# A down adapter's first factor multiplied beside the base down factor in 320-column products, and two buffers for context and value rows in the second attention

## The chip, the cores and the metric

One core of a Trainium2 chip runs the whole program in one launch. The metric is the device time of a run in microseconds (us); lower is better.

## The reference

Two transformer layers run on x of shape (16, 64, 256), that is 1024 tokens of width D = 256. Each has a gated cross attention and a gated feed-forward network:

```python
x = x + tanh(g_xattn[0]) * L0_xattn(layernorm(x), ctx)   # int8 fake-quantised projections, 16 heads
x = x + tanh(g_ffn[0])   * L0_ffn(layernorm(x))          # 1 of 8 experts, and a shared expert
x = x + tanh(g_xattn[1]) * L1_xattn(layernorm(x), ctx, ctx)  # one head; keys and values: the cached context, then new rows
x = x + tanh(g_ffn[1])   * L1_ffn(layernorm(x))
```

The last network is the one that the change touches most. I = 896, R = 64, E = 8 experts, each token takes 2 of them:

```python
base_g, base_u = x @ base_gate, x @ base_up
for e in range(8):
    g = base_g + x @ gate_A[e] @ gate_B[e] * SCALING
    u = base_u + x @ up_A[e] @ up_B[e] * SCALING
    h = silu(g) * u
    oe = h @ base_down + h @ down_A[e] @ down_B[e] * SCALING
    out += we[e] * oe                  # we[e]: the routing weight, 0 where e is not chosen
```

## The kernel before

Each engine has its own program in one block, and semaphores order them. `Banks` and `Stage` count, for each of the eight PSUM banks, how often it was filled (by TensorE) and emptied (by a reader). `claim` waits until a bank's last content was read, `filled` and `empty` signal, `wait_full` and `wait_emptied` wait.

The order in time is: first attention, first experts (24 tiles of 128 rows), second attention in four pairs of 128-row tiles, then a dense stage that computes `base_g` and `base_u` for all tokens and stores them as `base_rows`, with the routing on VectorE beside it, and at last the second expert stage.

**Second attention.** SyncE loads a pair's context rows (`ctx_in`, L526) and value rows (`v_keys`, L605, L606) into one buffer each, so a pair's load waits until TensorE has used the pair before. `tokens1` on TensorE waits for the load and turns the rows of the next pair behind the scores of this one. POOL loads the factors `gate_B` and `up_B` (L741); ahead of `up_B` it waits for the load of pair 1's context, and after it computes `base_lo` (L747), the low part of the dense factors. VectorE's `factor_parts` (L1862) and ScalarE's `split_factors` (L958) split the adapter factors between the steps of the pairs.

**Precision.** [...] Both factors are split in a high and a low part, and three products are summed: high by high, high by low, low by high. The base down factor is split once: `down_hi` by ScalarE in the dense stage, `down_lo` by POOL (L756).

**Second expert stage.** The 2048 chosen rows are sorted by expert into 23 tiles. TensorE's step for tile d also makes the gate and up products of tile d + 1 and turns the rows of tile d + 2. It goes: gate and up products of d + 1, first half (L1475, L1476); transposes of the hidden rows of d; second half; xa of d + 2; then `ha`, the hidden rows by the adapter's first factor `wdA1` (L1108, seven blocks of 64 columns in float32); 21 products with the base down factor (L1482, 256 columns) into bank 6; and `finish1`, two products of the inner rows with the second factor (L1520, L1521), which add to the same bank. VectorE copies the turned hidden rows out of PSUM (L1993) and makes their low part (L1998); ScalarE makes the high part from that copy. `result1` on ScalarE scales the row by the routing weight (L1053). POOL, for tile t and in this order: `gather_base(t + 2)` (L765), `gather_x(t + 3)` (L761), `hidden1` first half for t + 1 (L780), `add_result(t - 1)`, an indirect DMA that adds rows in DRAM (L772) and waits for all adds before it, and `hidden1` second half.

Of the kernel before, what the change touches and what calls it, by code (L numbers as in the profile page):

```python
# [7 lines left out]
F32 = mybir.dt.float32  # L8
# [3 lines left out]
ALU = mybir.AluOpType  # L12
# [28 lines left out]
class Stage:  # L41
# [22 lines left out]
    def wait_full(self, eng, name, i=0):  # L64
        bank, k = self.count(name, i)
        eng.wait_ge(self.banks.full_sem[bank], k + 1)
# [38 lines left out]
def flamingo_two_layers(nc, x, ctx_tokens, g_xattn, g_ffn, l0x, l0f, l1x, l1f, out):  # L105
# [34 lines left out]
    with ExitStack() as stack:  # L140
# [70 lines left out]
        X = sb("X", [P, NT * D])  # L211
        XN = sb("XN", [P, NT * D])
# [11 lines left out]
        base_hi = early.one_pass("base_hi", [P, KD, 2, F1], at=0)  # L224

# [5 lines left out]
        wdiag = small_rings.carve([P, 2, 2, P])  # L231
        small_rings.next_tenants()
# [14 lines left out]
        v_keys = proj.carve([P, 4, D])  # L247
# [25 lines left out]
        down = Shared("base_down", FB1 * D)  # L273
        base_down = down.carve([P, FB1, D])
        down_lo = down.one_pass("base_down_lo", [P, FB1, D], at=0)
# [25 lines left out]
        ctx_in = rings.carve([P, 2, D])  # L301
        xn = rings.carve([P, 2, D])
# [6 lines left out]
        down_hi = rings.one_pass("base_down_hi", [P, FB1, D])  # L309
        hidT_lo = rings.one_pass("hidT_lo", [P, FB1, P])  # L310
# [18 lines left out]
        hidT = rings0.carve([P, FB1, P])  # L329
# [65 lines left out]
        x_loaded, ctx_loaded, vctx_loaded = sem("x_loaded"), sem("ctx_loaded"), sem("vctx_loaded")  # L395
# [26 lines left out]
        hT_hi_ready, hT_lo_ready = sem("hT_hi_ready"), sem("hT_lo_ready")  # L422
# [48 lines left out]
        def ffn1_step(r, G=True, N=True):  # L471
            g, d, n = r + 1, r, r + 2
            return ([(f"g0_{g}", 0), (f"u0_{g}", 1)] * G + [(f"hT0_{d}", 4), (f"hT1_{d}", 5)] + [(f"xT_{n}", 7)] * N
                    + [(f"g1_{g}", 2), (f"u1_{g}", 3)] * G + [(f"xa_{n}", 7)] * N + [(f"ha_{d}", 4)]
                    + [(f"y_{d}", 6), (f"haT_{d}", 4)] + [(f"xaT_{n}", 7)] * N)
# [3 lines left out]
        ffn1 = banks.stage(ffn1_step(0) + ffn1_step(1), LOOPS1)  # L479
        ffn1_tail = banks.stage(ffn1_step(0) + ffn1_step(1, N=False) + ffn1_step(2, G=False, N=False))  # L480

        ffn1_last = ((0, True, True), (1, True, False), (2, False, False))

        def made(eng, name, tile, stage, i):

            if f"{name}_{tile}" in stage.at:
                stage.wait_emptied(eng, f"{name}_{tile}", i)
            else:
                ffn1.wait_emptied(eng, f"{name}_{tile + 2}", i if stage is ffn1 else LOOPS1, back=1)
# [7 lines left out]
        def in_ffn1(name, t, first):  # L497


            if t < first:  # L500
                return ffn1_head, f"{name}_{t}", 0
            at = t - first
            if at < 2 * LOOPS1:
                return ffn1, f"{name}_{at % 2 + first}", at // 2
            return ffn1_tail, f"{name}_{at - 2 * LOOPS1 + first}", 0


        inputT = [xnT, qT, *(r.rearrange("p a d -> p (a d)").rearrange("p (k t) -> p k t", k=KD) for r in (o_tok, y_tok))]
# [8 lines left out]
        def _(sp):  # L517
# [60 lines left out]

            sp.wait_ge(xn_stored, 16 * QUADS)
# [21 lines left out]
            def load_vctx(i):  # L601

                src = ctx_flat[bass.ds(i * (2 * P), 2 * P), :].rearrange("(a b s) d -> b s a d", a=2, b=2)
                v4 = v_keys[:, :, :].rearrange("p (a b) d -> p a b d", b=2)
                sp.dma_start(v4[S:P, :, 0, :], src[0]).then_inc(vctx_loaded, 16)  # L605
# [1439 lines left out]
```

## Time and profile before

| | us |
|---|---|
| median of 3 runs (lowest, highest) | 617.68 (612.88, 619.72) |
| profiled execution | 611.75 |
| its span | 609.8 |
| TensorE busy | 480.2 (79%) |
| VectorE busy | 321.1 (53%) |
| ScalarE busy | 244.2 (40%) |
| GpSimd (POOL) busy | 200.3 (33%) |

The span runs from the first to the last instruction of the profiled execution; the run's time lies around it. Busy shares are means over stages with different limits, so the parts below read stages. PE is TensorE, DVE VectorE, ACT ScalarE, SP SyncE. In a row, the output stands before the arrow and the inputs behind it, under the names of the memory regions that tiles share ("rings", "early", "proj", "att").

### The profile page before, as it was taken

To read this page: it belongs to the slowest core of one execution; us is meant where nothing else is said; L and a number is where in the kernel's file an instruction comes from. 1 tells how busy PE (TensorE), PEld (TensorE's weight loads), DVE (VectorE), ACT (ScalarE), POOL (GpSimd) and SP (SyncE) were. 2 spreads that over 40 slices of the span, in tenths; PEclk is the share of its full clock that TensorE was granted. 3 is DMA by queue.
4 is the path that set the end of the run, shared out by engine and by line. 5 is a ranking of instruction groups with operands and counts; after the bars stand their busy time and mean duration, and the time that the engine had idled before them with its cause. 6 is when DMAs were issued, how large, how long until landed. Compare 5 with 4: busy or idle time off the path is not lost.

```text
span 609.8 us, 9994 instructions
## 1 busy us (share of the span) xinstructions
PE 480.2 (79%) x2961; PEld 380.7 (62%) x2962; DVE 321.1 (53%) x710; ACT 244.2 (40%) x530; POOL 200.3 (33%) x193
## 2 busy tenths in 40 slices
PE   2598886668879883246985699869999999999982
PEld 2455753564445441235763688749888989888982
DVE  5866668454212223527366349435665656666660
ACT  2645954223222233012341144734455444554540
POOL 5000000014900003306000202146777777777651
PEclk9978999568999997588799689969999999999997
DMA  7980000022994213399410423554555544545513
GB/s 225 364 299 2 17 0 1 0 88 86 322 274 138 69 60 94 95 199 190 85 36 16 139 82 160 197 197 142 151 151 155 141 119 136 154 147 155 146 18 87
DMA packets 39525, 78.30 MB, mean 128 GB/s; under 512 B 4616, under 2 KB 31248, under 8 KB 39440
## 3 DMA queue, kind: packets, MB, share of 16 engines
q0 software_dynamic: 11840, 45.36, 27.2%
q1 hardware_dynamic: 27664, 32.67, 16.1%
q8 instruction: 12, 0.20, 0.1%
q14 instruction: 9, 0.07, 0.0%
HBM read 58.22 MB, written 20.84 MB: 130 GB/s over the span
## 4 chain that ended last, share of the span: by engine, by line
PE 60%; DVE 12%; DMA 10%; ACT 8%; issue 6%; SPq 1%; POOL 1%; POOLq 0%; DVEq 0%; ACTq 0%
PE bank L1108 18%; PE bank L1101 11%; PE bank L1482 9%; PE bank L1280 6%; ACT att L856 5%; DMA rings<-in_ctx 3%; PE bank L1475 3%; PE bank L1476 3%; DMA rings<-expert_inputs 3%; PE bank L1430 2%; PE bank L1431 2%; PE bank L1432 2%; DVE wdB_parts L1862 1%; DVE wB_parts L1862 1%; DMA wealth_bc<-in_L_ffn_expert_wealth 1%
## 5 line engine op out<-in xcount | busy, mean ns | idle before, releaser
L1101 PE MATMUL bank<-ident,rings 128*128 128x128 f32 x174 | 34.8, 312 | 42.9 <-issue 20.2
L780 POOL TENSOR_TENSOR early<-early 128x512 f32<-128x512 f32 (+1 forms) x46 | 52.6, 1145 | 42.2 <-ACT early L1048 42.0
L1979 DVE TENSOR_TENSOR early<-bank,proj 128x512 f32<-128x512 f32 (+1 forms) x92 | 52.8, 615 | 25.7 <-PE bank L1476 22.1
L685 POOL TENSOR_TENSOR rstd<-var_eps,minus_half 128x8 f32<-128x8 f32 x4 | 6.6, 1662 | 171.0 <-DVE var_eps L1624 171.0
L1280 PE MATMUL bank<-region,small_rings 128*128 (+1 forms) x96 | 52.7, 635 | 6.9 <-issue 5.7
L1101 PEld LDWEIGHTS bank<-ident,rings 128*128 128x128 f32 x174 | 23.2, 160 | 47.5 <-issue 35.0
L1101 PEld LDWEIGHTS bank<-ident,early 128*128 128x128 f32 x233 | 29.3, 152 | 32.5 <-issue 23.1
L1482 PE MATMUL bank<-base_down_hi,hidT_hi 128*128 128x256 f32 x161 | 49.2, 306 | 0.0
L1101 PE MATMUL bank<-ident,early 128*128 128x128 f32 x233 | 37.7, 296 | 11.7 <-POOL tile_expert L645 9.1
L772 POOL DMA_INDIRECT sum_rows<-yrow,add_ids x23 | 42.7, 1857 | 10.6 <-ACT yrow L1053 7.3
L1482 PE MATMUL bank<-base_down_hi,hidT_lo 128*128 128x256 f32 x161 | 45.4, 282 | 0.0
L1482 PE MATMUL bank<-base_down_lo,hidT_hi 128*128 128x256 f32 x161 | 45.4, 282 | 0.0
L1048 ACT ACTIVATE early<-early 128x512 f32<-128x512 f32 (+1 forms) x46 | 26.6, 579 | 37.9 <-DVE early L1979 37.9
L1108 PE MATMUL bank<-att,rings 128*128 x322 | 39.6, 275 | 1.9 <-DVE rings L1993 1.9
L824 ACT ACTIVATE proj<-bank 128x512 f32<-128x512 f32 (+3 forms) x48 | 24.6, 538 | 37.7 <-PE bank L1101 26.8
L1475 PE MATMUL bank<-wB_parts,xaT_hi 128*128 x92 | 38.6, 419 | 1.2 <-DVE xaT_lo L1984 1.2
L1108 PEld LDWEIGHTS bank<-att,rings 128*128 128x128 f32 x322 | 37.7, 192 | 2.5 <-issue 2.5
L1476 PE MATMUL bank<-wB_parts,xaT_lo 128*128 x92 | 34.7, 377 | 0.0
L928 ACT ACTIVATE early<-bank 128x256 f32<-128x256 f32 x24 | 9.2, 383 | 58.8 <-PE bank L1280 58.8
L761 POOL DMA_INDIRECT rings<-token_rows,gather_ids x23 | 22.2, 963 | 29.1 <-issue 29.1
L856 ACT ACTIVATE att<-bank,bk_heads,headmask 128x256 f32<-128x256 f32 x64 | 29.6, 620 | 3.8 <-PE bank L1108 3.8
L1998 DVE TENSOR_TENSOR hidT_lo<-rings,hidT_hi 128x512 fp32r<-128x512 f32 (+1 forms) x46 | 27.5, 636 | 6.4 <-ACT hidT_hi L824 6.4
(266 smaller groups left out, 1131.4 us busy)
## 6 DMA issues: line engine op xcount, KB each, us to landing
base_rows<-proj SPq DMA_DIRECT2D x8, 896.0 KB, 3.5
region<-in_L_ffn_gate_B POOLq DMA_DIRECT2D x2, 1792.0 KB, 15.9
region<-in_L_ffn_up_B POOLq DMA_DIRECT2D x2, 1792.0 KB, 15.9
rings<-expert_inputs SPq DMA_DIRECT2D x24, 128.0 KB, 2.1
expert_outputs<-yrow SPq DMA_DIRECT2D x24, 128.0 KB, 1.7
rings<-in_ctx SPq DMA_DIRECT2D x8, 256.0 KB, 3.8
expert_inputs<-yrow SPq DMA_DIRECT2D x2, 1024.0 KB, 9.3
region<-in_L_ffn_gate_w SPq DMA_DIRECT2D x2, 1024.0 KB, 8.9
```

Source lines behind the costliest of these rows:

```text
L772: pool.indirect_dma_start(sum_rows, bass.IndirectOffsetOnAxis(ap=add_ids[:, t:t + 1], axis=0), yrow[:, t % 2, :], None, compute_op=ALU.add ...
L780: pool.tensor_tensor(hid[:, t % 2, lo:hi], act_g[:, t % 2, lo:hi], hid[:, t % 2, lo:hi], ALU.mult).then_inc(hid1_ready, 1)
L856: ins = act.activation(kT_heads[:, m, :, h, :], psum[5][:, bass.ts(m, 2 * P)].rearrange("p (b s) -> p b s", b=4), ACT.Identity, bias=bk_he ...
L1048: act.activation(act_g[:, g % 2, lo:hi], act_g[:, g % 2, lo:hi], ACT.Silu).then_inc(silu1_ready, 1)
L1101: ins = pe.transpose(out[0:blk.shape[1], at:at + rows], blk, idt[0:rows, 0:rows])
L1108: ins = pe.matmul(out, lhsT, rhs, start=(n == 0), stop=(n == len(pairs) - 1))
L1280: ins = pe.matmul(psum[bank][:, 0:2 * F0], xT[:, s, k, :], wgu0[:, bass.ds(e * (KD * 2 * F0) + k * 2 * F0, 2 * F0)], start=(k == 0), stop= ...
L1475: pe.matmul(out, xaT_hi[:, g % 2, a, :], wB1_r[:, cols], start=True, stop=False)
L1476: stage.filled(pe.matmul(out, xaT_lo[:, g % 2, a, :], wB1_r[:, cols], start=False, stop=True), f"{name}{half}_{g}")
L1482: pe.matmul(psum[6][:, 0:D], h[:, f, :], w[:, f, :], start=(f == 0 and n == 0), stop=False)
L1979: stage.empty(tt(dst[:, g % 2, lo:hi], psum[2 * half + a][:, 0:hi - lo], gu_rows[:, g % 2, a, lo:hi], ALU.add), f"{name}{half}_{g}")
L1998: tt(hidT_lo[:, lo:hi, :], hidT[:, lo:hi, :], hidT_hi[:, lo:hi, :].bitcast(F32), ALU.subtract).then_inc(hT_lo_ready, 1)
```

## The change

**Expert stage.** The adapter's first factor of a tile's expert now lies beside the base down factor, so that one product of 320 columns makes both: 64 columns of `ha` and 256 of the base result. There are two places for it, left of the base factor for even tiles and right of it for odd ones. ScalarE (`factor_high`) and VectorE (`factor_low`) split the next tile's factor in every step; both read the tile's expert into a register. The separate `ha` product goes. The inner rows of tile d are turned and multiplied in the step of tile d + 1 (f = d - 1 in the code), into bank 5, and VectorE's new `result1` adds them to the row that ScalarE wrote from the base part. The high and low parts of the hidden rows are made from PSUM, without the copy in between. `add_result` waits for `result1`, and POOL's order is both halves of `hidden1`, then `add_result(t - 1)`. `down_lo` now lies where X and XN were, so POOL makes it behind the first two `gather_base`.

**Second attention.** Context and value rows have two buffers each. Context of pairs 0 and 1 and values of pair 0 are loaded at the start of the first expert stage, values of pair 1 at its end, later ones when their buffer is free. POOL no longer waits for a context load ahead of `up_B`. TensorE's loop over the pairs is written out.

```diff
+        DW = D + 2 * R
+        x_and_xn = Shared("x_and_xn", 2 * NT * D)
+        down_lo = x_and_xn.one_pass("base_down_lo", [P, FB1, DW], at=0)
+        v_keys = [proj.carve([P, 4, D]), v_keys_1]
+        ctx1_in = [ctx_in, ctx_in_1]
-        down_hi = rings.one_pass("base_down_hi", [P, FB1, D])
+        down_hi = rings.one_pass("base_down_hi", [P, FB1, DW])
...
             load(1, 1)
+            load_ctx1(0)
+            load_vctx(0)
+            weights1.wait_full(sp, "l1T3")
+            load_ctx1(1)
...
-            load_ctx(0)
-            load_vctx(0)
-            with sp.Fori(0, QUADS - 1) as i:
-                attn1_head.wait_full(sp, "ctxT", i)
-                load_ctx(i + 1)
-                attn1.wait_full(sp, "o", i)
-                load_vctx(i + 1)
+            load_vctx(1)
+            for pair in range(QUADS - 2):
+                stage, i = of_pair(pair)
+                stage.wait_full(sp, "ctxT", i)
+                load_ctx1(pair + 2)
+                attn1.wait_full(sp, "o", pair)
+                load_vctx(pair + 2)
...
-                if a == 1:
-                    pool.wait_ge(ctx_loaded, 16 * (QUADS + 2))
...
-            pool.wait_ge(down_hi_ready, 1)
-            pool.tensor_tensor(down_lo[:, :, :], base_down[:, :, :], down_hi[:, :, :].bitcast(F32), ALU.subtract).then_inc(down_lo_ready, 1)
...
             gather_base(1)
+            pool.wait_ge(y_added, 16 * 2)
+            input1.wait_full(pool, f"xnT{QUADS - 1}")
+            pool.wait_ge(down_hi_ready, 1)
+            pool.tensor_tensor(down_lo[:, :, R:R + D], base_down[:, :, :], down_hi[:, :, R:R + D].bitcast(F32), ALU.subtract
+                               ).then_inc(down_lo_ready, 1)
...
                 if t + 1 < TILES1:
                     hidden1(t + 1, 0)
+                    hidden1(t + 1, 1)
                 if t > 0:
                     add_result(t - 1)
-                if t + 1 < TILES1:
-                    hidden1(t + 1, 1)
```

On ScalarE:

```diff
+            def inner_rows(stage, i, f, t):
+                of_tile(Stage.wait_full, act, "y", f, stage, i)
+                at = (f % 2) * (R + D)
+                act.activation(ha[:, f % 2, :].rearrange("p (c r) -> p c r", c=2),
+                               psum[6][:, at:at + R].rearrange("p (c r) -> p c r", c=1).broadcast_to([P, 2, R]),
+                               ACT.Copy, scale=LORA).then_inc(ha_copied, 1)
+                act.wait_ge(y_added, t * 16 + 16)
+                ins = act.activation(yrow[:, f % 2, :], psum[6][:, R:R + D], ACT.Identity, scale=slot_w[:, bass.ds(t, 1)])
+                ffn1.empty(ins, "y_1")
+            def factor_high(g, t):
+                e = act.value_load(tile_expert[0:1, bass.ds(t + TILES0, 1)], min_val=0, max_val=E - 1)
+                at = (g % 2) * (R + D)
+                copy(down_hi[:, :, at:at + R], wdA1[:, bass.ds(e * (FB1 * R), FB1 * R)].rearrange("p (f r) -> p f r", f=FB1)
+                     ).then_inc(wdA_hi_ready, 1)
```

On TensorE; the lines from `stage.claim` on are the end of its step:

```diff
-                stage.filled(product(psum[4][:, 0:R], [(hidT[:, f, :], wdA1[:, bass.ds(expert(d) * (FB1 * R) + f * R, R)])
-                                                       for f in range(FB1)]), f"ha_{d}")
+            def down1(blocks, s):
+                at = s * R
                 for f in blocks:
+                    for h, w in ((hidT_hi, down_hi), (hidT_hi, down_lo), (hidT_lo, down_hi)):
+                        ins = pe.matmul(psum[6][:, at:at + R + D], h[:, f, :], w[:, f, at:at + R + D],
+                                        start=(f == 0 and w is down_hi and h is hidT_hi), stop=(f == FB1 - 1 and h is hidT_lo))
...
+                stage.claim(pe, f"y_{d}", i)
+                pe.wait_ge(wdA_lo_ready, t + 1)
+                stage.wait_emptied(pe, f"hT0_{d}", i)
+                down1(range(4), s)
+                if done:
+                    inner_rows(stage, i, f, t - 1)
+                if N:
+                    next_xaT(stage, i, n)
+                stage.wait_emptied(pe, f"hT1_{d}", i)
+                stage.filled(down1(range(4, FB1), s), f"y_{d}")
+                if done:
+                    finish1(stage, i, f, expert)
```

On VectorE; the last lines are the end of its step:

```diff
+            def factor_low(g, t):
+                e = dve.value_load(tile_expert[0:1, bass.ds(t + TILES0, 1)], min_val=0, max_val=E - 1)
+                at = (g % 2) * (R + D)
+                dve.wait_ge(wdA_hi_ready, t + 1)
+                tt(down_lo[:, :, at:at + R], wdA1[:, bass.ds(e * (FB1 * R), FB1 * R)].rearrange("p (f r) -> p f r", f=FB1),
+                   down_hi[:, :, at:at + R].bitcast(F32), ALU.subtract).then_inc(wdA_lo_ready, 1)
+            def result1(stage, i, f, t):
+                stage.wait_full(dve, f"yb_{f}", i)
+                stage.empty(stt(yrow[:, f % 2, :], psum[5][:, 0:D], slot_w[:, bass.ds(t, 1)], yrow[:, f % 2, :], ALU.mult, ALU.add),
+                            f"yb_{f}")
...
+                if done:
+                    inner_low(stage, i, f, t - 1)
+                if N:
+                    next_xaT(stage, i, n, t + 3)
+                if done:
+                    if G:
+                        factor_low(g, t + 1)
+                    result1(stage, i, f, t - 1)
```

## Rows read from the trace of the kernel before

**Rows 1.** Stages: PE, PEld, DVE, ACT, POOL busy us; granted clock; DMA share; GB/s.
```profile
233.00:290.00 57.00, 21.99 (x116) 17.53 (x116) 27.16 (x47) 12.25 (x18) 20.20 (x15) 0.71 0.68 153
...
420.00:570.00 150.00, 149.51 (x1109) 135.22 (x1110) 94.62 (x183) 74.52 (x182) 110.37 (x91) 1.00 0.52 144
```

**Rows 2.** Chain of waits in the second attention: start us, us, what.
```profile
257.20 17.17 DMA rings<-in_ctx
...
278.32 6.91 DVE wdB_parts L1862
...
294.42 2.59 PE bank L1108 x32
```

**Rows 3.** Timeline of the second attention: start us, us, engine, line [idle before].
```profile
253.64 1.59 POOL L741 DMA_DIRECT2D region<-in_L_ffn_gate_B  x2
...
265.47 0.43 DVE L1838 TENSOR_SCALAR rings<-XN 128x512 f32<-128x512 f32 x1
...
274.65 0.69 POOL L741 DMA_DIRECT2D region<-in_L_ffn_up_B  x1 [19.42 <-DMA rings<-in_ctx]
...
276.21 7.92 POOL L747 TENSOR_TENSOR base_lo<-att,base_hi 128x1792 fp32r<-128x1792 f32 x2
```

**Rows 4.** Timeline of POOL and VectorE in the dense stage.
```profile
366.88 4.11 POOL L756 TENSOR_TENSOR base_down_lo<-base_down,base_down_hi 128x1792 fp32r<-128x1792 f32 x1 [23.28 <-ACT base_down_hi L824]
367.67 3.46 DVE L1784 TENSOR_TENSOR route_tmp<-route_tmp,chosen 128x128 f32<-128x128 f32 x1
```

**Rows 5.** Chain of waits, one product in two tile steps, 18 apart.
```profile
421.92 2.21 PE bank L1108 x18
...
570.53 2.22 PE bank L1108 x18
```

**Rows 6.** Timeline of TensorE in the dense stage.
```profile
373.81 0.50 PE L1430 MATMUL bank<-base_hi,xT_hi 128*128 128x512 f32 x1 [0.58 <-DVE xT_lo L1905]
```

**Rows 7.** Timeline of TensorE in one tile step.
```profile
462.60 0.33 PE L1476 MATMUL bank<-wB_parts,xaT_lo 128*128 x1
...
462.77 0.34 PE L1475 MATMUL bank<-wB_parts,xaT_hi 128*128 x1
...
463.81 1.72 PE L1108 MATMUL bank<-att,rings 128*128 x14
...
465.33 0.36 PE L1482 MATMUL bank<-base_down_hi,hidT_hi 128*128 128x256 f32 x1
...
466.72 0.28 PE L1482 MATMUL bank<-base_down_hi,hidT_lo 128*128 128x256 f32 x1
```

**Rows 8.** Timeline of POOL in the same tile step.
```profile
462.43 1.29 POOL L780 TENSOR_TENSOR early<-early 128x512 f32<-128x512 f32 x1 [1.36 <-ACT early L1048]
...
463.87 1.89 POOL L772 DMA_INDIRECT sum_rows<-yrow,add_ids  x1
...
465.92 1.00 POOL L780 TENSOR_TENSOR early<-early 128x384 f32<-128x384 f32 x1 [0.16 <-ACT early L1048]
...
467.08 0.99 POOL L765 DMA_INDIRECT proj<-base_rows,gather_ids  x1 [0.15 <-issue]
...
468.37 0.96 POOL L761 DMA_INDIRECT rings<-token_rows,gather_ids  x1 [0.30 <-issue]
```

**Rows 9.** Groups of instructions by form, VectorE, 420 to 570 us.
```profile
L1998 DVE TENSOR_TENSOR hidT_lo<-rings,hidT_hi 128x384 fp32r<-128x384 f32 x18 | 9.8, 546 | 0.0
...
L1984 DVE TENSOR_TENSOR xaT_lo<-bank,xaT_hi 128x256 fp32r<-128x256 f32 x18 | 7.7, 426 | 0.6
```

**Rows 10.** One tile's instructions, tile_expert: duration ns min/median/max.
```profile
L1274 PEldq TENSOR_LOAD <-tile_expert x46: 297/304/992, 165.8 to 575.7; - x46
```

**Rows 11.** Chain of waits at the expert stage's head and end.
```profile
400.06 5.79 DMA proj<-base_rows,gather_ids
...
592.86 4.42 DMA sum_rows<-yrow,add_ids
```

**Rows 12.** Timeline of POOL at the end.
```profile
599.37 1.57 POOL L772 DMA_INDIRECT sum_rows<-yrow,add_ids  x1 [4.95 <-ACT yrow L1053]
```

More of the change, by code:

```diff
@@ new lines, in next_haT @@
+            def next_haT(stage, i, f):
+                stage.wait_full(act, f"haT_{f}", i)
+                copy(haT_hi[:, f % 2, :], psum[4][:, 0:P]).then_inc(haT_hi_ready, 1)
+            def factor_high(g, t):
[3 more added lines that the diff above has]
+                     ).then_inc(wdA_hi_ready, 1)
@@ L1081, in _ @@
             next_rows(ffn1_head, 0, 1)
+            act.wait_ge(slots_ready, 2)
+            dense1.wait_full(act, f"u1_{NT - 1}")
+            act.wait_ge(parts_ready, PARTS)
+            factor_high(0, 0)
             silu1(ffn1_head, 0, 0, 0)
@@ L1226, in _, with ffn_input @@
             attend0(attn0_tail, 0, False, QUADS - 1)
-            def ffn_input(stage, before, w):
+            def ffn_input(stage, before, w, inputT):
                 def turn(p):
@@ L1412, in _ @@
             values1(attn1_head, 0)
-            with pe.Fori(0, QUADS - 1) as i:
-                attend1(attn1, i, True, i)
+            for pair in range(QUADS - 1):
+                attend1(attn1, pair, True, pair)
             attend1(attn1_tail, 0, False, QUADS - 1)
-            ffn_input(input1, NT, confT)
+            ffn_input(input1, NT, confT, inputT1)
             pe.wait_ge(base_lo_ready, KD)
@@ L1493, in main1 @@
                 for half, blocks in ((0, range(4)), (1, range(4, FB1))):
-                    pe.wait_ge(hid1_ready, (done - 1) * 2 + (2 * d + half + 1))
-                    transposes(stage, f"hT{half}_{d}", i, psum[4 + half], [hid[:, s, bass.ts(f, P)] for f in blocks], ident)
+                    pe.wait_ge(hid1_ready, t * 2 + (half + 1))
+                    transposes(stage, f"hT{half}_{d}", i, psum[4 + half], [hid[:, s, bass.ts(b, P)] for b in blocks], ident)
                 if N:
@@ L1882, in attend1 @@
                 if front:
-                    values1(stage, i)
+                    values1(stage, i, pair + 1)
                 factor_parts(pieces[3:4])
@@ L2009, in _ @@
             next_xaT(ffn1_head, 0, 1, 2)
+            factor_low(1, 1)
+            step1(ffn1_first, 0, 0, 0, 16, done=False)
             with dve.Fori(0, LOOPS1) as i:
-                for r in range(2):
-                    step1(ffn1, i, r, i * 2, i * 16 + (16 if r == 0 else 32))
-            for r, G, N in ffn1_last:
-                step1(ffn1_tail, 0, r, 2 * LOOPS1, 16 * (LOOPS1 + 1) if r == 0 else 16 * (LOOPS1 + 2), G, N)
+                for r in (1, 2):
+                    step1(ffn1, i, r, i * 2 + r, i * 16 + 32)
+            step1(ffn1_tail, 0, 1, 2 * LOOPS1 + 1, 16 * (LOOPS1 + 2), N=False)
+            step1(ffn1_tail, 0, 2, 2 * LOOPS1 + 2, 0, G=False, N=False)
+            inner_low(ffn1_tail, 0, 2, TILES1 - 1)
+            result1(ffn1_tail, 0, 2, TILES1 - 1)
 _INS = {
```

242 lines of the change are left out of this document (123 added, 119 removed).

## The prediction

> **What bounds the kernel now.** I read the stages first: between 420 and 570 us TensorE is busy 149.5 of 150 us at full granted clock, so the second expert stage is bound by TensorE's own work; between 233 and 290 us it is busy 22 of 57, so the start of the second attention is bound by something else [rows 1]. Then the chain of waits. In the attention it names two long pieces: a context load of 17.17 us and a VectorE factor piece of 6.91 us, before the second pair's scores at 294.42 [rows 2]. In the expert stage it repeats one pattern: from the product at 421.92 to the same product 18 tiles later is 148.61 us, or 8.26 us a tile [rows 5]. There are 23 tiles, so this stage decides most.
>
> **Attention: the load.** The load of pair 1's context is issued at 257.20 behind two factor transfers that POOL issued at 253.64, and lands at 274.37 [rows 2, 3]. The change loads it long before, so TensorE turns pair 1's tokens as soon as VectorE has copied them, at 265.5 + 0.43 = 265.9 [rows 3], and not at 274.4. POOL no longer waits for that load either: it issues the second factor's transfers right behind the first, some 17 us before 274.65, and begins base_lo (two instructions, 7.92 us) at 265.9 and not at 276.2 [rows 3]. That matters because the 6.91 us piece on VectorE is no slow piece. It ends at 285.23, 1.1 us after base_lo ends (284.13): VectorE was shut out while POOL worked. Another pair shows the same rule: a VectorE operation on 128x128 elements with both inputs in SBUF starts at 367.67, inside POOL's 4.11 us, and ends at 371.13, 0.14 after POOL's 370.99 [rows 4]. So VectorE waits for base_lo in the changed kernel too, only 10.3 us earlier: -10.3.
>
> What is late next is the load for pair 2. It is issued at about 257 as before's was, now with both factors' transfers in front. Pair 2's tokens are turned behind pair 1's scores, 294.42 + 2.59 - 10.3 = 286.7 [rows 2]. In the rows a load behind one such transfer pair came 274.37 - 253.64 = 20.7 after it began; a second pair, at the same pace of some 16 us (two transfers queued one behind the other; my estimate from that 20.7), puts it at about 290.3, a stall of 3.6. Bounds: 0 (it slips past) to 3.6; I take 3.6, as the 17.17 us row is the nearest. Attention together: -6.7.
>
> The rule of the Trainium skill, "DMA: Bandwidth & Descriptors", section "Queues, rings and completion order", is against this: it says that an engine takes turns between queues packet by packet, so SyncE's load would not sit behind POOL's. By it the sum keeps the whole -10.3. The 17.17 us row speaks against it; it is a rival below.
>
> **Routing.** POOL's down_lo moves out of the dense stage, so the VectorE operation that it held for 3.46 us [rows 4] takes its usual fraction of a microsecond. TensorE works on meanwhile and waited only 0.58 us for VectorE afterwards [rows 6]. Bounds 0 to -3.2; I take -0.5, the wait itself.
>
> **Head of the expert stage.** down_lo (4.1 us) now follows the second gather_base on POOL. The first gather is issued at 400.06 [rows 11], the second some 1.3 later, so POOL is at it from about 402.3 to 406.4. VectorE's first factor_low has both inputs in SBUF, so it is shut out until then and ends near 406.9; the base additions behind it began at 405.85, when the gather landed [rows 11]. Bounds 0 to +1.3; I take +1.0.
>
> **The tile step.** Removed on TensorE: the product with the adapter's first factor, 14 instructions from 463.81 to the next product at 465.33, 1.52 us [rows 7]. Added: 21 products become 320 columns wide and not 256. Twelve at 256 start from 465.33 to 466.72, 0.126 each; two at 384 start 0.17 apart [rows 7]; halfway is 0.15, so 21 x 0.024 = 0.5 (bounds 0 and 21 x 0.044 = 0.9). TensorE's own step becomes 8.26 - 1.52 + 0.5 = 7.24. The loss of VectorE's two copies and the new split in PSUM lie beside TensorE, as does ScalarE's factor_high. The register loads for the expert on ScalarE and VectorE are not in the trace; TensorE's take 0.30 [rows 10]. Bounds 0 to 0.31 each; I take 0, since VectorE is waiting at that point anyway.
>
> But a new ring closes through POOL. Before, the result of tile t was written by ScalarE at the end of its step and POOL's add had the whole next step. Now the result is finished one step later, by VectorE (result1), and VectorE reaches it behind factor_low. POOL's queue is in order: add_result, gather_base, gather_x, hidden1 twice. So a late result delays the next tile's hidden1; and factor_low, with two SBUF inputs, is shut out while hidden1 runs. Laid out from result1's end, POOL has 0.15 + 1.89 (add) + 0.15 + 0.99 + 0.30 + 0.96 + 0.15 + 1.29 + 1.00 = 6.88 us until hidden1's second half ends [rows 8] (0.15 and 0.30 are its idle times there). In a step of 7.24 hidden1 would thus end just when factor_low wants to begin or after it, as its expert's split and the turned rows of the next tile come late in the step. Then factor_low: by the 0.14 us for 128 columns after the shut-out ended [rows 4], 448 columns take 0.49 (unhindered at most 0.64, scaled from 0.546 for 384 [rows 9]). Then result1, 256 wide from PSUM: 0.43, by the nearest row [rows 9]. The ring is 6.88 + 0.49 + 0.43 = **7.80 us**, over TensorE's 7.24. Bounds: 7.24 (they miss each other) and 8.1 (0.64, and one more idle time). I take 7.80: POOL's five instructions leave no other place for hidden1. Gain 21 x (8.26 - 7.80) = -9.7. The last tile has no successor and is free of the ring: 1.52 - 0.5 = -1.0.
>
> [...]
>
> **Tail.** Before, the second-last add was issued at 592.86 and landed 4.42 later, before the last was issued at 599.37 [rows 11, 12]. After, the second-last result appears only at the end of the last step, where before the last one did; the last add waits for that landing (each add waits for all before it). The last tile's longer chain (copy, transpose, split, product, addition) runs inside that wait. +4.4, less some 0.2 as one step's end is shorter: +4.2.
>
> **Sum.** -6.7 - 0.5 + 1.0 - 9.7 - 1.0 + 4.2 = -12.7 us. Against the profiled execution (609.8 span, 611.75 in all) that is 599.1. The median of the three runs shown is 5.9 above it; against 617.68 the time is **605**.
>
> **Rivals.**
> - *No collision.* factor_low slips in ahead of hidden1 and the step is TensorE's 7.24: 21 x 1.02 = -21.4 in place of -9.7, sum -24.4, 593. For: VectorE has idle time in a step. Against: the order of POOL's queue.
> - *Taking turns.* The load for pair 2 is not held up, the page's rule above: 3.6 more, 601. Against: 17.17 us.
> - *The ring eats nearly all.* Step 8.1 to 8.2, sum about -6 to -4, 611 to 613: the change would do what it says on TensorE, and the time wouldn't follow.
> - *Slower: the gather in the ring.* gather_base now follows the add directly and late in the step, so from a result to the one two tiles on: add 1.89, waits 0.25, landing L, then VectorE's step of 7.8 up to the result. Two steps must hold this. At L = 5.8 [rows 11] it is 15.7, 7.87 a step, a tie. It decides from L = 6.6, where the step is 8.26. If the gather's data queued behind the add's (L = 8), the step would be 8.97: +14.9 in place of -9.7, sum +11.9, 630. Against: the 5.8 was measured with a second gather behind it, and the engines had time to spare.
>
> **How the numbers follow.** Forecast 0.47, no collision 0.20, taking turns 0.14, ring eats all 0.12, slower 0.07. The range reaches from no collision with both loads quick (590) to the ring at 8.2 (614). A measurement of this kernel can tell about 1% from no change, here 6 us: faster by more (under 611.5) holds the first three and a little of the fourth, 0.81; within it 0.12; slower 0.07.
>
> **What would show it.** The step in the chain of waits: 7.8, with idle time on TensorE before the product of the next rows (att with small_rings), and factor_low's duration on VectorE well over 0.64, ending 0.5 behind hidden1. No ha product in the step. A pair 1 turn at 266 and one wait for a context load near 287. Two sum_rows adds 4.4 apart at the end. A step near 7.25 or near 8.3 would make me wrong; so would base additions that wait for the gather.

## The result and the profile after

The changed kernel takes 596.28 us (median of 4 runs, 593.32 to 600.07); before, on the same chip, 616.65 (4 runs). The ratio is 0.968, 95% interval 0.959 to 0.976: faster, by some 20 us. Of all runs below, two slow ones (583.98 us of four_edits, 949.69 of the kernel before) are in the medians but not in the ratios. The profiled execution took 594.93 (span 592.9) against 611.75 (609.8), 16.9 us less. By stage, from landmarks in the two traces:

| from, to | before | after | difference | forecast |
|---|---|---|---|---|
| start to the third rstd on POOL (252.00, 251.24) | 252.00 | 251.24 | -0.8 | 0 |
| to the fourth rstd: the second attention | 85.35 | 76.11 | -9.2 | -6.7 |
| to tile 0's first base down product: dense, routing, head | 78.19 | 77.02 | -1.2 | +0.5 |
| to tile 21's first base down product: 21 steps | 173.18 (8.25 each) | 163.37 (7.78 each) | -9.8 | -9.7 |
| to the end | 21.08 | 25.16 | +4.1 | +3.2 |

The second attention, in the timeline (start us, us, engine, line, operation), where [rows 2, 3] showed the late load and base_lo at 276.21:

```profile
254.46 1.39 POOL L765 DMA_DIRECT2D region<-in_L_ffn_up_B  x2
...
256.27 0.41 SPq L596 DMA_DIRECT2D rings<-in_ctx  x1
...
265.50 7.89 POOL L771 TENSOR_TENSOR base_lo<-att,base_hi 128x1792 fp32r<-128x1792 f32 x2 [9.64 <-DVE rings L1896]
265.90 3.58 DVE L1928 TENSOR_SCALAR nmax<-nmax 128x2 f32<-128x2 f32 x1
...
272.44 2.04 DVE L1920 SCALAR_TENSOR_TENSOR wdB_parts<-att,below,rings 128x1024 fp32r<-128x1024 f32 x1 [0.82 <-ACT rings L984]
...
283.17 1.05 PE L1161 MATMUL bank<-turned,rings 128*64 128x64 f32 x21 [0.94 <-DVE x_and_xn L1948]
```

base_lo starts 10.7 us earlier and the second pair's scores come at 283.17, 11.3 earlier than the 294.42 of [rows 2]. No wait for a context load is left. Something else stands there: a tensor_scalar of 128x2 elements takes 3.58 us beside base_lo, and took 0.17 before. The transfers of this stretch (KB each, median us from issue to landing; of the two gate_B transfers one landed after 11.6 us and one after 21.0, of the two up_B after 29.0 and 37.7):

```profile
region<-in_L_ffn_gate_B POOLq DMA_DIRECT2D x2, 1792.0 KB, 16.3
region<-in_L_ffn_up_B POOLq DMA_DIRECT2D x2, 1792.0 KB, 33.3
rings<-in_ctx SPq DMA_DIRECT2D x1, 256.0 KB, 17.9
```

The load of the third pair's context, issued behind both transfer pairs, lands 17.9 us later, at 274.1: half a microsecond ahead of the last gate_B transfer and 19 us ahead of the last up_B one.

One step of the tile loop in the timeline, where [rows 7, 8] showed one of before. The first two lines are the end of the step ahead of it:

```profile
452.26 2.26 POOL L802 TENSOR_TENSOR early<-early 128x512 f32<-128x512 f32 x2
...
454.20 0.81 DVE L2050 TENSOR_TENSOR base_down_lo<-att,base_down_hi 128x448 fp32r<-128x448 f32 x1 [0.45 <-issue]
...
455.59 1.29 DVE L2037 TENSOR_TENSOR early<-bank,proj 128x512 f32<-128x512 f32 x2 [0.18 <-DMA proj<-base_rows,gather_ids]
...
456.31 0.63 ACT L1074 ACTIVATE early<-early 128x512 f32<-128x512 f32 x1 [1.41 <-DVE early L2037]
...
457.33 0.38 ACT L850 ACTIVATE small_rings<-bank 128x256 f32<-128x256 f32 x1
...
457.97 0.71 PE L1161 MATMUL bank<-att,small_rings 128*128 x4 [0.50 <-ACT small_rings L850]
...
458.43 0.39 PE L1537 MATMUL bank<-base_down_hi,hidT_hi 128*128 128x320 f32 x1
...
459.88 2.25 POOL L802 TENSOR_TENSOR early<-early 128x512 f32<-128x512 f32 x2
...
462.18 0.62 DVE L2050 TENSOR_TENSOR base_down_lo<-att,base_down_hi 128x448 fp32r<-128x448 f32 x1 [0.54 <-issue]
...
462.72 0.48 DVE L2059 SCALAR_TENSOR_TENSOR yrow<-bank,slot_w,yrow 128x256 f32<-128x256 f32 x1
...
463.48 1.61 POOL L794 DMA_INDIRECT sum_rows<-yrow,add_ids  x1 [1.35 <-DVE yrow L2059]
...
465.39 0.98 POOL L787 DMA_INDIRECT proj<-base_rows,gather_ids  x1 [0.30 <-issue]
```

Read it from 455.59 on as a chain: base adds, SiLU, copy of the turned rows, the adapter's product (TensorE waits 0.50 for the copy), the base down products, factor_low, result1, the add, the base gather. The gather's landing releases base adds again. The chain of waits names that landing in one step of two (start us, us, what):

```profile
449.99 5.48 DMA proj<-base_rows,gather_ids
...
465.39 5.94 DMA proj<-base_rows,gather_ids
```

By groups from 404 to 568 us (last columns: busy us, mean ns of one; idle time ahead of them and what ended it):

```profile
L2037 DVE TENSOR_TENSOR early<-bank,proj 128x512 f32<-128x512 f32 x42 | 27.0, 685 | 5.1 <-DMA proj<-base_rows,gather_ids 3.9 <-PE bank L1529 1.0
...
L2050 DVE TENSOR_TENSOR base_down_lo<-att,base_down_hi 128x448 fp32r<-128x448 f32 x20 | 13.9, 693 | 9.8 <-issue 9.8
```

and for GpSimd's add

```profile
L794 POOL DMA_INDIRECT sum_rows<-yrow,add_ids x20 | 32.3, 1613 | 30.7 <-DVE yrow L2059 30.7
```

GpSimd waits for result1 for 1.5 us in each step. The forecast ring has some 1.1 of that in it (factor_low's 0.49, result1's 0.43, an idle time of 0.15), so the wait alone refutes nothing; factor_low tells the two apart. Its median is 0.626 us, its mean 0.693. Between the adds at 432.29 and 565.52 lie 17 distances. In six of them factor_low is shut out, as at 454.20 above: it takes 0.76 to 0.90 us and ends 0.5 behind hidden1 (454.52), and the adds lie 7.61 or 7.62 apart. In the other eleven, as at 462.18, it is free, and the adds lie 7.72 to 8.32 apart. Ahead of each factor_low stand 0.49 us that the profile gives to nothing, where VectorE loads the expert's register. At the end, the last two adds, which answer to [rows 11, 12]:

```profile
577.99 1.57 POOL L794 DMA_INDIRECT sum_rows<-yrow,add_ids  x1 [4.11 <-DVE yrow L2059]
582.61 1.55 POOL L794 DMA_INDIRECT sum_rows<-yrow,add_ids  x1 [3.05 <-DMA sum_rows<-yrow,add_ids]
```

The last add now waits for the landing of the one before it.

### The profile page after: what moved, and what is told of

Same layout as the page of the kernel before. It is cut to its first block, busy times and chain, and to the rows that moved or that the text cites. A ratio compares the mean times of both kernels' runs of the same rounds, so it can differ in the third digit from the quotient of the medians.

```text
span 592.9 us, 9431 instructions
## 1 busy us (share of the span) xinstructions
PE 456.4 (77%) x2639; PEld 354.9 (60%) x2640; DVE 317.1 (53%) x711; ACT 252.5 (43%) x554; POOL 193.9 (33%) x193
## 4 chain that ended last, share of the span: by engine, by line
PE 39%; DMA 14%; issue 14%; DVE 12%; ACT 9%; POOL 8%; POOLq 0%; DVEq 0%; SPq 0%; ACTq 0%
PE bank L1161 14%; DMA proj<-base_rows,gather_ids 8%; PE bank L1154 7%; PE bank L1333 6%; ACT att L882 5%; POOL early L802 3%; DMA rings<-expert_inputs 3%; PE bank L1483 2%; POOL sum_rows L794 2%; PE bank L1485 2%; PE bank L1484 2%; DMA sum_rows<-yrow,add_ids 2%; PE bank L1537 2%; DMA x_and_xn<-in_x 1%; DVE wB_parts L1920 1%
## 5 line engine op out<-in xcount | busy, mean ns | idle before, releaser
L1154 PE MATMUL bank<-ident,rings 128*128 128x128 f32 x166 | 32.2, 301 | 30.4 <-issue 20.8
L1537 PE MATMUL bank<-base_down_hi,hidT_hi 128*128 128x320 f32 x161 | 53.5, 333 | 1.8 <-DVE hidT_lo L2069 1.8
L794 POOL DMA_INDIRECT sum_rows<-yrow,add_ids x23 | 37.0, 1609 | 40.4 <-DVE yrow L2059 37.3
L1537 PE MATMUL bank<-base_down_hi,hidT_lo 128*128 128x320 f32 x161 | 49.8, 309 | 0.0
L1537 PE MATMUL bank<-base_down_lo,hidT_hi 128*128 128x320 f32 x161 | 49.7, 309 | 0.0
L1154 PE MATMUL bank<-ident,early 128*128 128x128 f32 x241 | 39.3, 296 | 11.9 <-POOL tile_expert L671 9.1
L1154 PEld LDWEIGHTS bank<-ident,rings 128*128 128x128 f32 x166 | 21.1, 153 | 35.0 <-issue 26.4
L2069 DVE TENSOR_TENSOR hidT_lo<-bank,hidT_hi 128x512 fp32r<-128x512 f32 (+1 forms) x46 | 28.5, 620 | 13.6 <-ACT hidT_hi L850 13.6
L1537 PEld LDWEIGHTS bank<-base_down_hi,hidT_hi 128*128 128x128 f32 x161 | 30.3, 188 | 2.3 <-issue 2.3
L1161 PE MATMUL bank<-turned,proj 128*128 128x256 f32 x96 | 28.0, 451 | 4.2 <-ACT turned L850 4.1
```

The lines of the kernel that those rows point to most:

```text
L794: pool.indirect_dma_start(sum_rows, bass.IndirectOffsetOnAxis(ap=add_ids[:, t:t + 1], axis=0), yrow[:, t % 2, :], None, compute_op=ALU.add ...
L1154: ins = pe.transpose(out[0:blk.shape[1], at:at + rows], blk, idt[0:rows, 0:rows])
L1161: ins = pe.matmul(out, lhsT, rhs, start=(n == 0), stop=(n == len(pairs) - 1))
L1537: ins = pe.matmul(psum[6][:, at:at + R + D], h[:, f, :], w[:, f, at:at + R + D], start=(f == 0 and w is down_hi and h is hidT_hi), stop=(f ...
L2069: stage.empty(tt(hidT_lo[:, lo:hi, :], psum[4 + half][:, 0:(hi - lo) * P].rearrange("p (f t) -> p f t", f=hi - lo), hidT_hi[:, lo:hi, :].b ...
```

## Experiments

All start from the changed kernel. "Step" is the mean of 21, from the first base down product of tile 0 to that of tile 21 in the profiled execution; the ratio is to the kernel before on the same chip, with its 95% interval.

| kernel | median us (before) | ratio | step us |
|---|---|---|---|
| changed | 596.28 (616.65) | 0.968 (0.959 to 0.976) | 7.78 |
| single_rows | 605.02 (615.61) | 0.989 (0.980 to 0.997) | 7.74 |
| gathers_first | 589.51 (615.61) | 0.962 (0.954 to 0.970) | 7.47 |
| copies_first | 590.28 (615.61) | 0.963 (0.955 to 0.971) | 7.58 |
| gathers_copies | 580.40 (615.61) | 0.945 (0.936 to 0.954) | 7.15 |
| row_gather_first | 592.45 (610.45) | 0.972 (0.967 to 0.978) | 7.72 |
| no_split | 591.17 (610.45) | 0.967 (0.962 to 0.971) | 7.59 |
| four_edits | 578.61 (610.45) | 0.946 (0.942 to 0.951) | 7.15 |
| second_bulk_later | 596.64, one run (610.45) | | 7.76 |
| low_part_earlier | 589.66 (611.23) | 0.964 (0.961 to 0.967) | 7.71 |
| four_orders | 575.82 (611.23) | 0.941 (0.938 to 0.945) | 7.15 |

The kernel before took 5 us less in the later two groups of runs than in the first two, so kernels of different groups are compared by their ratios, and by the step, which doesn't hold what the other stages do.

**The two parts of the change.** single_rows takes the double buffers back, and with them the early loads and the missing wait ahead of `up_B`.

```diff
-        v_keys = [proj.carve([P, 4, D]), v_keys_1]
+        v_keys = [proj.carve([P, 4, D])] * 2
-        ctx1_in = [ctx_in, ctx_in_1]
+        ctx1_in = [ctx_in] * 2
...
             for a, name in enumerate(("gate", "up")):
+                if a == 1:
+                    pool.wait_ge(ctx1_loaded[1], 16)
```

> The changed kernel with one buffer again for context and value rows, their loads issued and waited for as in the kernel before; the tile loop stays as changed. The prediction put the double buffers at 6.7 us: then this kernel takes about 603 us. If the stall of 3.6 us that the prediction expected at the second pair isn't there, as the trace after suggests (first scores of the second attention pair 11.3 us earlier, the FFN's input 10.0 us earlier, of which 0.8 lay ahead of the second attention), the buffers are worth 9.2 to 10.5 us: about 606 us. The tile loop's step stays at 7.77 us in either case.

It took 605.02, 8.7 more than the changed kernel: between the two, nearer to the larger. By the ratios it is some 13 us (0.989 against 0.968). In its trace the attention is 88.17 us long, against 76.11 with double buffers and 85.35 before: the buffers and what goes with them are worth 12.1 us in this code. (The stages ahead of it took 2.8 us less in this execution; they vary from 247.6 to 253.3 us over these kernels.) The rest of the change alone has a gain in the tile loop and losses at the end and in the attention (2.8 us), and a ratio of 0.989: about 1%, with an interval that reaches to 0.997.

**What sets the step.** Three runs part the prediction's ring from the ring through the base gather. gathers_first:

```diff
             for t in range(TILES1):
-                if t + 2 < TILES1:
-                    base_used(t)
-                    gather_base(t + 2)
-                if t + 3 < TILES1:
-                    rows_turned(t + 1)
-                    gather_x(t + 3)
                 if t + 1 < TILES1:
                     hidden1(t + 1, 0)
                     hidden1(t + 1, 1)
+                gathers(t + 1)          # both gathers of the next iteration
                 if t > 0:
                     add_result(t - 1)
```

> The changed kernel with another order on GpSimd alone: the gathers of base rows and token rows go right behind the products of the hidden halves, ahead of the add of the finished tile. Theory of the gather ring (result1, add, gather, landing, base adds, in turn with the adds' own step of 7.5 us): the gather is issued about 1.9 us earlier, its landing has slack, every step takes the shorter of the two sizes seen, 7.5 us; 21 steps times 0.27 give 5.7 us, so about 590.5 us. Theory of the prediction (the ring of GpSimd's own work with the factor subtraction shut out): the same instructions in the ring, step stays at 7.8 us, about 596 us. Theory of ScalarE's order alone (one ring from base adds to base adds, of 7.5 to 7.8 us): no change.

The block `gathers(t)` holds the two removed gathers and is called once for tile 0 ahead of the loop. From the second to the twentieth every step lies between 7.47 and 7.55 us, where the changed kernel's went from 7.44 to 8.41, and VectorE waits for no base gather any more (10 times in the changed kernel, from 412 to 565 us). The forecast of the gather ring held, 7.47 for 7.5. But what I wrote there for the prediction's ring was misread: this order takes result1 out of that ring too. So the next kernel moves the token gather alone.

```diff
...
+                rows(t + 1)             # gather_x of the next iteration
                 if t > 0:
                     add_result(t - 1)
+                base(t + 1)             # gather_base, still behind the add
```

> The changed kernel with another order on GpSimd alone: only the gather of token rows goes ahead of the add of the finished tile; the gather of base rows stays behind the add. This is meant to part two theories that the order with both gathers ahead leaves together, since that order, rightly read, also takes result1 out of the prediction's ring. Theory of the prediction (GpSimd's product of hidden halves, then the shut-out factor subtraction, then result1, then the add, in one ring): 1.27 us of GpSimd's work now lies beside the subtraction and result1, the ring falls under TensorE's own step, 7.2 to 7.3 us, about 585 us. Theory of the gather ring (result1, add, base gather, landing, base adds): nothing in it moves, step 7.77 us, about 596 us.

The step stays at 7.72 and base adds wait for the base gather 9 times, 4.7 us in all: the gather ring, not the prediction's. The group of base adds from 404 to 568 us in this kernel, and below it in gathers_first:

```profile
L2045 DVE TENSOR_TENSOR early<-bank,proj 128x512 f32<-128x512 f32 x42 | 27.0, 685 | 5.7 <-DMA proj<-base_rows,gather_ids 4.7 <-PE bank L1537 1.0
...
L2041 DVE TENSOR_TENSOR early<-bank,proj 128x512 f32<-128x512 f32 x42 | 26.8, 678 | 1.0 <-PE bank L1533 1.0
```

Its factor_low has a mean of 0.626 us, so what shut-out there was is gone; the step is 0.06 us shorter. The next kernel leaves out the split for all tiles but the first two:

```diff
-                    if G:
-                        factor_high(g, t + 1)
...
-                    if G:
-                        factor_low(g, t + 1)
```

> The changed kernel with the per-tile split of the down adapter's first factor left out of the loop: ScalarE's copy and VectorE's subtraction, with its register load, run for tiles 0 and 1 only, and the other tiles use those two factors, so the output isn't the reference's. Theory of the prediction (the shut-out subtraction sets the ring): the step falls to TensorE's own, 7.2 to 7.3 us, about 585 us. Theory of the gather ring: result1 comes 0.37 us earlier, and two steps share that, so 7.77 - 0.2 = 7.5 to 7.6 us, about 591 us.

7.59: again the gather ring. All of the per-tile split, register load and subtraction, costs 0.19 us a step while that ring stands. copies_first changes ScalarE's order:

```diff
-                if G:
-                    silu1(stage, i, 0, g)
                 stage.wait_full(act, f"hT0_{d}", i)
                 copy(hidT_hi[:, 0:4, :], ...)
                 if N:
                     next_rows(stage, i, n)
+                if G:
+                    silu1(stage, i, 0, g)
```

> The changed kernel with another order on ScalarE alone: the copies of the first hidden half and of the turned token rows go ahead of the first SiLU half. Theory of ScalarE's order: the tokens' first factor starts 0.5 us earlier on TensorE in each step, step 7.77 - 0.5 = 7.25 us, about 585.5 us. Theory of the gather ring: only the part from the base adds to result1 gets 0.5 us shorter, and two steps share it, so 7.77 - 0.25 = 7.5 us, about 591 us. Theory of the prediction (GpSimd's ring): no change or worse, as the SiLU half that GpSimd's product waits for comes 0.9 us later; 596 to 600 us.

7.58, near the gather ring's 7.5 and above it. The reason is the prediction's own mechanism. GpSimd's timeline in this kernel:

```profile
455.11 1.61 POOL L794 DMA_INDIRECT sum_rows<-yrow,add_ids  x1 [1.17 <-DVE yrow L2059]
457.03 0.98 POOL L787 DMA_INDIRECT proj<-base_rows,gather_ids  x1 [0.30 <-ACT early L1074]
458.31 0.96 POOL L783 DMA_INDIRECT rings<-token_rows,gather_ids  x1 [0.30 <-ACT early L1074]
459.30 2.26 POOL L802 TENSOR_TENSOR early<-early 128x512 f32<-128x512 f32 x2
462.73 1.61 POOL L794 DMA_INDIRECT sum_rows<-yrow,add_ids  x1 [1.17 <-DVE yrow L2059]
```

and its factor_low, by group:

```profile
L2050 DVE TENSOR_TENSOR base_down_lo<-att,base_down_hi 128x448 fp32r<-128x448 f32 x21 | 23.4, 1113 | 10.4 <-issue 10.4
```

VectorE comes to factor_low at 461.0, inside hidden1 (459.30 to 461.56), and ends at 462.05, 0.49 behind it. The ring from add to add is 7.62 us, and this is no single step: from 432.25 to 538.94 all 14 distances between adds are 7.61 to 7.64. So the shut-out ring is real, and lies just under the changed kernel's 7.78; it sets the step once ScalarE's order has made VectorE earlier.

Both orders together:

> Both orders together. Gather ring with ScalarE's order behind it: with the gather out of the way the step is what TensorE and the copies leave, 7.5 - 0.5 = 7.0 us, close to TensorE's own work of about 7.0 us; 21 steps times 0.77 give 16 us, about 580 us. If ScalarE's order counts for nothing once the gathers are early, 7.5 us a step and 590 us. Theory of the prediction (GpSimd's ring of 7.8): 596 us, no gain from either.

7.15 us. TensorE is now the bound (the columns are those of [rows 1]):

```profile
420.00:550.00 130.00, 129.39 (x853) 115.28 (x852) 90.59 (x180) 81.00 (x201) 105.45 (x90) 1.00 0.57 162
```

In the changed kernel the same stretch has TensorE busy 118.98 of 130. The steps alternate between 6.98 and 7.38; the longer one has 0.35 us more in the first half of its gate and up products, up to the transposes behind them (1.42 for 1.07). Why stays open.

**The load behind the transfers.**

```diff
             for a, name in enumerate(("gate", "up")):
+                if a == 1:
+                    pool.wait_ge(ctx1_loaded[0], 32)
```

> The changed kernel with GpSimd's wait put back ahead of the second bulk transfer (up_B), now for the context load of the third pair; the double buffers stay. Theory of the prediction (a small load queues behind all bulk transfers issued before it): the load lands 17 us after its issue with one bulk ahead, against 33 us or more with two; but the trace after shows 17.9 us with two. Theory that it waits behind the one in progress only: 17 to 18 us here too, the same as with both, and the time stays at about 596 us, 0 to 3 us more because base_lo starts as late as 274 us and its collisions move.

```profile
region<-in_L_ffn_up_B POOLq DMA_DIRECT2D x2, 1792.0 KB, 16.3
rings<-in_ctx SPq DMA_DIRECT2D x1, 256.0 KB, 17.6
proj<-in_ctx SPq DMA_DIRECT2D x2, 128.0 KB, 2.9
```

17.6 us with the second transfer held back, 17.9 with it queued: the second one adds nothing. The value rows here, issued from 271.7 on, when the first pair is nearly through (its last transfer landed at 274.2), take 2.9. The attention is 78.5 us long, 2.4 more than without the edit, within the 0 to 3 expected; the one run can't be compared more closely.

What the load does meanwhile is in the trace. In the changed kernel no packet of it moves from 256 to 262 us. From 263 to 272 us its queue (q1) and the factors' (q0) move the same number of packets (packets, MB, share of 16 engines):

```profile
q0 software_dynamic: 267, 1.80, 88.9%
q1 hardware_dynamic: 266, 0.26, 14.9%
```

So they take turns, but the load's packets are of 1 KB and the factors' of 7 KB. From 263 us on the load isn't behind the transfers but beside them, and slow: another load of 256 KB, at 137.67, took 2.7 us in all.

**The end and the first attention pair.** four_edits adds to gathers_copies an earlier finish of tile 21 and a wait on GpSimd:

```diff
             pool.wait_ge(xn1_ready, 2)
+            pool.wait_ge(nmax_ready, 1)
...
+                if early:               # last step only
+                    inner_rows(stage, i, f, t - 1)
                 down1(range(4), s)
...
+                if early:
+                    finish1(stage, i, f, expert)
                 stage.filled(down1(range(4, FB1), s), f"y_{d}")
```

> The changed kernel with both orders of the tile loop (GpSimd's gathers ahead of the add, ScalarE's copies ahead of the first SiLU half) and two more edits. GpSimd's first product with the base weights' low part waits until VectorE has the first pair's negated maxima: in the trace after the small tensor_scalar behind them took 3.58 us (0.17 elsewhere) beside that product, so the second attention pair's scores come 3.4 us earlier, if nothing behind it is shut out in its place (a wdB_parts piece may be, for 1 to 2 us, with slack of its own). TensorE finishes tile 21 ahead of the last base down products of tile 22: the add of tile 21 goes out about 2.5 us earlier, the last add waits for its landing, so the end comes 2 to 3 us earlier. In all about 580.4 - 6 = 574.5 us; 580 if both edits are only filled by other waits.

A ratio of 0.946, where gathers_copies had 0.945: no gain can be seen, as two changes of about the same size cancel. The end came 1.4 us earlier (last add 7.8 us behind the last tile's first base down product, 9.3 in the changed kernel), less than the 2 to 3 expected. The first pair got worse: from its maxima to the second pair's 20.8 us, against 19.3. The maxima's small operation is free (0.17), and two wdB_parts pieces are shut out in its place, 1.27 each when free:

```profile
265.14 2.25 DVE L1929 SCALAR_TENSOR_TENSOR wdB_parts<-att,below,rings 128x1024 fp32r<-128x1024 f32 x1 [1.07 <-ACT rings L989]
...
267.93 4.38 DVE L1929 SCALAR_TENSOR_TENSOR wdB_parts<-att,below,rings 128x1024 fp32r<-128x1024 f32 x1
```

TensorE waits 3.06 us behind them, up to 273.28. At that point the pair is still 1.7 us ahead of the changed kernel (11.7 us behind the maxima, 13.5 there). The loss comes after it: the granted clock is 0.50 from 276 to 282 us, and the eight products at 275.08 take 3.78 us, for 1.99 in the changed kernel at 1.00.

low_part_earlier moves the same work the other way, to where VectorE reads PSUM:

```diff
-            pool.wait_ge(xn1_ready, 2)
+            attn1_head.wait_emptied(pool, "ctxT", 0)
```

> The changed kernel with one wait on GpSimd put earlier: the low part of the base weights is made as soon as ScalarE has copied the first pair's turned context rows, at about 257 us, where VectorE has only copies out of PSUM to do, and not at 265.5 us beside the small tensor_scalar behind the first maxima (3.58 us there, 0.17 elsewhere) and the first wdB_parts piece (2.04 us, 1.27 elsewhere). If those two shut-outs are what the first pair loses, the second pair's scores come 3.4 to 4.2 us earlier (15.1 to 15.9 us behind the first pair's instead of 19.3, near the 14.9 of the later pairs), about 592.3 us. If the work only collides elsewhere, as it did when the same work was moved behind the maxima (20.8 us), 596 us or more.

```profile
257.55 7.91 POOL L771 TENSOR_TENSOR base_lo<-att,base_hi 128x1792 fp32r<-128x1792 f32 x2 [1.10 <-ACT turned L850]
...
264.18 1.56 DVE L1896 TENSOR_SCALAR rings<-x_and_xn 128x512 f32<-128x512 f32 x1
...
266.23 0.17 DVE L1928 TENSOR_SCALAR nmax<-nmax 128x2 f32<-128x2 f32 x1
...
269.35 1.28 DVE L1920 SCALAR_TENSOR_TENSOR wdB_parts<-att,below,rings 128x1024 fp32r<-128x1024 f32 x1 [1.07 <-ACT rings L984]
```

16.1 us from maxima to maxima, 3.2 less. The tokens' tensor_scalar is held now, 1.56 us for 0.43, until base_lo ends at 265.46, but that lies ahead of the first maxima. What is left over the later pairs' 14.9 goes with the clock: the sixteen products behind the maxima take 5.41 us, with a mean granted clock of 0.77 and 0.81 in two stretches of 4 us, and 3.72 in the next pair at 1.00. The whole attention went from 76.1 to 73.7 us, as the last pair lost 1.0 more to the clock (last section); the ratio went from 0.968 to 0.964, which fits, but the intervals overlap.

Everything that helped, in one kernel:

> The changed kernel with four changes of order and none of work: GpSimd's gathers ahead of the add, ScalarE's copies ahead of the first SiLU half, tile 21 finished on TensorE ahead of the last base down products of tile 22, and the low part of the base weights made earlier. From the runs so far: step 7.15 us (TensorE's own), the end 1.4 us earlier, and 3.4 to 4.2 us in the first attention pair: 580.4 - 1.4 - 4 = 575 us. If the last doesn't hold, 579 us.

575.82 us, near the 575 expected, though in a group of runs in which the kernel before was 4 us quicker; a ratio of 0.941 to it, 0.004 under gathers_copies, with overlapping intervals. In the traces its attention is 3.9 us and its end 1.5 us shorter than in gathers_copies, as expected. It does the same work as the changed kernel in another order.

## Why the prediction was right or wrong

The sign was right (faster, at 605 for 596.28). Of the 8.7 us of the miss, 4.2 are in the sum (-12.7 for -16.9) and 4.5 in the step from a profiled execution to a median: before, the median lay 5.9 above the profiled one; after, 1.4. Inside the sum, errors of both signs stand against each other, so its nearness to the result is in part luck.

- **Attention, base_lo earlier (-10.3): right in kind.** From the first pair's maxima to the second's it was -11.8 (31.1 to 19.3), and the wdB_parts piece fell from 6.91 to 2.04. I followed the piece and left out the small tensor_scalar on the chain; it took back 3.4 us, as low_part_earlier shows by getting 3.2 of them.
- **"What is late next is the load for pair 2" (+3.6): wrong.** The step that failed is the estimate that a second transfer pair in front adds its own 16 us. It adds nothing: 17.9 us against 17.6 in second_bulk_later. The rival of taking turns had it right, and the 17.17 us row, which I held against it, goes with it: the two queues move packets in equal numbers, of 7 and of 1 KB (267 and 266 in 9 us of the changed kernel). Its rule, in the Trainium skill's "DMA: Bandwidth & Descriptors", section "Queues, rings and completion order" (a DMA engine switches between its queues at packet boundaries), gives no long wait behind another queue's second transfer, and with that the rows agree. Why no packet of the load moves in its first 6 us stays open.
- **The last pair (0): missed.** It costs 2.25 us more than before, see the last section.
- **Routing and head (-0.5 + 1.0):** -1.2, and all of it ahead of the first base gather, which stands 61.6 us behind the fourth rstd (62.7 before). The head from there took 15.5 us in both kernels. down_lo (4.0 us) did shut out the first factor_low, 1.95 us for 0.63, as forecast; but tile 0's ha product, 1.5 us before, is gone here too, and the sum left it out.
- **TensorE's own step (7.24): right.** 320-column products lie 0.146 apart (forecast 0.15), and where TensorE is the bound the step is 7.15.
- **"The ring is 6.88 + 0.49 + 0.43 = 7.80": right in size by luck, wrong in cause.** 7.78 was measured, and the ring does close in six of 17 steps, at 7.61 or 7.62. In the others factor_low is free, and the step is longer all the same. Two terms were mis-sized: the add took 1.61 and not 1.89, and the register load on VectorE, which I put at 0, stands at 0.49 ahead of factor_low and can let it come just after hidden1's end (462.18 and 462.13 in the step shown). What set the step is the mechanism of my slower rival, the gather in the ring. Its sum holds with this trace's numbers: from base adds at 455.59 to the add at 463.48 7.89, add and gap 1.91, landing and start 6.07, together 15.87 for two steps, as the next base adds behind that landing start at 471.46. I had given it a tie at L = 5.8 and thought of it only as a loss; the landing took 5.9 here and 5.6 in the median, and so it gave the forecast's number. The prediction's own sign of being wrong, base additions that wait for the gather, is there (10 times). row_gather_first shows it: the forecast ring is out of the way there and the step is 7.72. In gathers_first no base adds wait for a gather and the step is 7.47. copies_first shows the forecast ring in step after step, at 7.62, though base adds wait for the gather there too (7.0 us in all). A kernel that moves only the base gather, with the forecast ring left in place, was not run.
- **Shut-out, in general: right, and wider than I drew it.** I looked for it only at operations with two SBUF inputs. The Trainium skill's "SBUF — State Buffer", section "Who interferes with whom", says that tensor_scalar can take both port pairs and then contends with GpSimd for the whole of an instruction. The trace agrees: 3.58 us for 0.17 and 1.56 for 0.43, both tensor_scalar from SBUF to SBUF.
- **Tail (-1.0 + 4.2):** +4.1 measured: the step to the last tile is 0.9 us shorter (5.61 for 6.53) and what follows 5.0 longer, with the last add waiting 3.05 us for the landing before it, as forecast.

## What to carry to other kernels

In an in-order queue that issues both a step's late output and an early input of a later step, put the input first: this order alone was worth 0.3 us a step, and with ScalarE's copies for TensorE ahead of work that is needed later, 0.6. A ring over two steps counts half per step, so it hides under one-step rings of about its size; when a sum of one ring comes out right, check in the trace that the wait it is built on is there in every step. Before moving a GpSimd operation, list what VectorE does beside it by its operands: reads of PSUM went on here, and SBUF-only subtractions and scalings waited.

## What the runs showed of the hardware that was not expected

The granted clock fell in the last attention pair of the changed kernel, with the same instructions as before. The view of equal stretches has for the kernel before (granted clock third from the end)

```profile
332.00:335.00 3.00, 2.12 (x10) 1.44 (x8) 1.54 (x6) 0.60 (x1) 0.00 (x0) 1.00 0.00 0
```

and for the changed one

```profile
320.00:323.00 3.00, 2.31 (x7) 1.61 (x6) 1.14 (x4) 0.60 (x1) 0.00 (x0) 0.50 0.00 0
```

so the output product of that pair took 3.78 us (eight products at 1.2 GHz) and 1.99 before (at 2.4 GHz). TensorE had worked with short waits of 0.5 to 1.6 us in both kernels ahead of it. All the kernels of this study with the changed layout show it, 1.8 to 3.4 us longer from the last pair's maxima to the end of the attention; why it falls in them and not before stays open.

It fell in the first pair of the changed kernel as well, behind TensorE's wait of 3.85 us for the held tensor_scalar: 0.57 from 270 to 274 us. The same sixteen products there and one pair later, at 1.00:

```profile
270.88 5.13 PE L1161 MATMUL bank<-turned,proj 128*128 128x256 f32 x16
...
286.73 3.72 PE L1161 MATMUL bank<-turned,proj 128*128 128x256 f32 x16
```

VectorE sometimes gets in between two GpSimd instructions and sometimes not: the first wdB_parts piece of four_edits ended some 1.1 us behind the first half of base_lo, while the 6.91 us piece of [rows 2] waited for both halves. In four_edits GpSimd was the longer for it: both halves took 8.91 us there, and 7.89 in the changed kernel. And not all from SBUF to SBUF waits: a reciprocal of 128x2 beside base_lo took 0.15 us (271.46 in the changed kernel), as it does in the next pair.
